# Source rows gathered in list order beside the counting sort, carried by its scatter and loaded plainly in the first attention; one reciprocal per head there; one list stage instead of two

## The chip, the cores and the metric

The kernel runs on one core of one Trainium2 chip. The metric is the device time of one execution in microseconds (us). The core's engines run programs of their own and meet at semaphores: TensorE (PE in the profile, PEld for its weight loads), VectorE (DVE), ScalarE (ACT), GpSimd (POOL) and SyncE (SP). Transfers are issued by SP, ACT or POOL and carried by 16 DMA engines; the indirect ones, whose rows are picked by a list of indices, are all issued by POOL.

## The reference

The graph has 50,000 nodes with 128 features and 25,000 edges. Four layers follow each other, each with a residual and a layer norm. What matters here is the first, a graph attention, whose edges are grouped by their source (`row`):

```
al = einsum('nhd,hd->nh', h, att_l);  ar = einsum('nhd,hd->nh', h, att_r)     # h = (x @ W.T) by 8 heads of 16
alpha = exp(leaky(al[row] + ar[col])) * pos[col]
rowsum = segment_sum(alpha, row);  inv = 1.0 / rowsum + 1e-16
out = segment_sum((alpha * inv[row])[:, :, None] * h[col], row)
x = layernorm(x + out)
```

The later layers (two gated convolutions, a second attention with a feed-forward net, three mean aggregations) group the edges by target; the change leaves them as they are.

## The kernel before

The edges are taken in 49 blocks of 4 tiles of 128 edges (`EDGE_BLOCKS`, `TB`), the nodes in 98 blocks of 512. The program is a row of phases, with a barrier between them:

- `setup` loads weights and lists and turns the edge lists into tiles (`payload`: four words per edge, which are key, other end, weight and a zero; list 0 has the source as its key, list 1 the target).
- `sort_edges` is a counting sort of both lists. In the **counting** half DVE writes one-hot rows of each key (`oh_part`, L449, and `oh_col`, L402), and PE adds them up. In the **placing** half PE, ACT and DVE find each edge's rank and so its place, and POOL scatters the edge's four words to it in `sorted_dram` (L613: 4 tiles, 2 lists, 49 blocks, 392 scatters of 128 rows). Beside both halves the phase normalises all nodes of x: SP loads a block (`load_x`, L362) into one of four slots `xv`, DVE takes statistics, ACT normalises, and SP stores the result (L366) and the rows with their node value behind them (`xa`, `rows_with_vec`, L368). `load_x` waits until the store from four blocks earlier has landed, and in SP's order that store stands right ahead of it.
- `sorted_lists` runs once per list: three loads of the sorted words (shifted by -1, 0 and +1 rows), DVE compares neighbours, PE turns the columns into index tiles (`at_key`, `at_other`, `at_end`), and the second run also works out inverse degrees.
- `attend_layer0` is the first attention. Per block POOL gathers the sources' rows of x (`xs_rows`, L794, four DMAs) and the others' rows (`xd_rows`, L798, four), 6 blocks ahead in a ring of 8, and scatters the results (L806, four). SP writes zeros for later phases (L825). The order on PE, DVE and ACT is written out by `edge_steps`: in step n, PE does `turn_out(n-2)`, `turn_rows(n)`, `products(n)`; DVE does `find_offset(n-3)`, `statistics(n-2)`, `add_up(n-1)`, `rectify(n)`. A number behind each is how many blocks it lags.
- The other phases follow.

Two waits set a loop over blocks in the first attention. In `products`, the product `p_nv` may not be written before the running sum over the block before has read the bank that it shares (`p_alpha` is `p_nv`):

```
if later(b, 1):
    pe.wait_ge(asum_done, b)          # products: ahead of p_nv
...
dve.wait_ge(z_done, b + 1)            # rectify: behind p_nv and p_z on PE
```

so each step passes from the scan `asum` (L948, DVE) to `p_nv` and `p_z` (L856, L862, L863, PE), to `rectify` (L969, L973, DVE), and through DVE's own list to the next `asum`.

## Time and profile before

| what | us |
|---|---|
| median of 3 runs (lowest, highest) | 6360.39 (6356.05, 6360.62) |
| the profiled execution's own time | 6367.25 |
| its span, from the first to the last instruction | 6365.5 |
| busy in it: PE, DVE, ACT, POOL | 4288.2, 4265.6, 2959.8, 4201.4 |

The profiled execution is 6.9 us above the median of the other runs, and some 2 us of its time lie outside its span. The busy times are sums over phases that are limited by different engines, so none of them can be read as the bound of the whole; each phase has to be looked at by itself. The phases that are changed lie one behind the other in the first quarter of the span.

### The profile page before, as it was taken

The numbers are of one execution on the slowest core, as the hardware profiler recorded it, in microseconds if no ns is written. First come the engines' busy times: TensorE is split into PE (matmuls) and PEld (weight loads), VectorE is DVE, ScalarE is ACT, GpSimd is POOL, SyncE is SP. The second block draws the span as 40 slices with busy tenths as digits, with TensorE's granted clock in tenths as the row PEclk, the third lists the DMA queues.
The fourth block names the chain that finished last, engine by engine and source line by source line (L and its number), as shares of the span: only waits on it lengthen the run. The fifth ranks groups of instructions, "written<-read, shape, count | busy, mean of one in ns | idle before, by whom it ended". The sixth has DMA issues, their size and how long they took to land. (4 is left out here: it accounts for less than half of the span.)

```text
span 6365.5 us, 84629 instructions
## 1 busy us (share of the span) xinstructions
PE 4288.2 (67%) x17991; PEld 2603.1 (41%) x17991; DVE 4265.6 (67%) x12951; ACT 2959.8 (46%) x6470; POOL 4201.4 (66%) x4624
## 2 busy tenths in 40 slices
PE   4688734444788788655888869999766566645520
PEld 1244323332555455333555544444444344434410
DVE  7999967777444566697888858888622244445568
ACT  3466624444343344476333338888633233322247
POOL 0077757777777777533777756666577777777766
PEclk7699967777899899899999989999888788888975
DMA  4455456554777788798222212222366588878889
GB/s 131 155 134 129 126 186 180 169 180 121 208 208 208 248 281 278 263 370 306 89 88 86 87 61 98 102 102 101 117 181 181 158 271 253 254 258 300 302 282 335
DMA packets 839329, 1206.87 MB, mean 190 GB/s; under 512 B 126937, under 2 KB 433128, under 8 KB 838932
## 3 DMA queue, kind: packets, MB, share of 16 engines
q1 hardware_dynamic: 712768, 955.48, 46.7%
q0 software_dynamic: 122304, 245.49, 12.9%
q8 instruction: 133, 2.18, 0.1%
q10 hardware_dynamic: 3910, 1.98, 0.1%
q14 instruction: 214, 1.75, 0.1%
HBM read 750.91 MB, written 452.10 MB: 189 GB/s over the span
## 5 line engine op out<-in xcount | busy, mean ns | idle before, releaser
L613 POOL DMA_INDIRECT sorted<-payload,sort_place x392 | 382.3, 975 | 418.6 <-DVE sort_place L508 304.8
L1042 POOL DMA_INDIRECT sage_rows<-pair,at_other x392 | 390.5, 996 | 143.4 <-issue 115.8
L1141 PE MATMUL sage_p_m<-sage_ut,all_w 128*128 128x512 f32 x588 | 369.9, 715 | 151.2 <-DVE sage_ot L1252 147.2
L1050 POOL DMA_INDIRECT pair<-sage_y,at_pair x392 | 391.1, 998 | 119.4 <-issue 117.6
L1176 ACT ACTIVATE sage_ut<-sage_p_t 128x512 f32<-128x512 f32 x294 | 177.1, 602 | 518.3 <-PE sage_p_t L1127 512.3
L1930 PE MATMUL ffn_p_h<-ffn_xt,Wf 128*128 128x512 f32 x784 | 403.3, 597 | 3.0 <-ACT ffn_xt L1960 3.0
L1938 PE MATMUL ffn_p_f<-ffn_hidden,Wf 128*128 128x512 f32 x784 | 399.8, 592 | 0.0
L1252 DVE TENSOR_SCALAR sage_ot<-sage_p_m,vec 128x512 f32<-128x512 f32 x196 | 146.3, 747 | 339.8 <-PE sage_p_m L1141 337.2
L1967 ACT ACTIVATE ffn_hidden<-ffn_p_h,vec 128x512 f32<-128x512 f32 x392 | 268.4, 685 | 143.7 <-PE ffn_p_h L1930 143.7
L1240 DVE SCALAR_TENSOR_TENSOR conv_prod<-conv_p_m,vec,conv_gate 128x512 f32<-128x512 f32 x196 | 146.9, 750 | 257.7 <-ACT conv_gate L1182 143.1
L1842 POOL TENSOR_TENSOR ffn_rstd<-ffn_shifted,neg_half 128x4 f32<-128x4 f32 x294 | 297.1, 1010 | 23.1
L547 PE MATMUL sort_look<-sort_base,sort_oh_turned 128*128 128x391 f32 x784 | 311.1, 520 | 0.0
L1127 PE MATMUL sage_p_t<-ident,sage_h 128*128 128x128 f32 x784 | 146.5, 318 | 234.4 <-DVE sage_h L1232 234.4
L847 PE MATMUL layer_p_s<-ident,layer_xs_rows 128*128 128x128 f32 x196 | 51.7, 415 | 361.8 <-DMA layer_xd_rows<-rows_with_vec,at_other 361.8
L1162 ACT ACTIVATE sage_y<-sage_p_y,inverse_degrees 128x128 f32<-128x128 f32 x588 | 168.1, 368 | 263.3 <-PE sage_p_y L1115 243.3
L1840 POOL TENSOR_TENSOR ffn_shifted<-ffn_mv,eps 128x4 f32<-128x4 f32 x294 | 58.5, 199 | 301.9 <-DVE ffn_mv L1871 301.4
L1182 ACT ACTIVATE conv_gate<-conv_p_m,vec 128x512 f32<-128x512 f32 x196 | 134.8, 688 | 239.7 <-PE conv_p_m L1138 239.7
L1042 POOL DMA_INDIRECT conv_rows<-pair,at_other x196 | 197.1, 1006 | 71.6 <-issue 58.8
L1352 POOL DMA_INDIRECT sums<-layer_y,at_end x196 | 192.7, 983 | 75.8 <-issue 59.1
L794 POOL DMA_INDIRECT layer_xs_rows<-in_x,at_key x196 | 187.6, 957 | 81.4 <-issue 53.6
L1344 POOL DMA_INDIRECT layer_xs_rows<-x,at_other x196 | 191.6, 978 | 74.3 <-issue 57.9
L1050 POOL DMA_INDIRECT by_target<-sage_y,at_end x196 | 197.3, 1007 | 60.5 <-issue 58.5
(320 smaller groups left out, 14486.1 us busy)
## 6 DMA issues: line engine op xcount, KB each, us to landing
sage_a<-pair SPq DMA_DIRECT2D x196, 512.0 KB
pair<-layer_zeros SPq DMA_DIRECT2D x98, 512.0 KB
conv_a<-pair SPq DMA_DIRECT2D x98, 512.0 KB
pair<-sage_yo SPq DMA_DIRECT2D x196, 256.0 KB
sage_same<-same SPq DMA_DIRECT2D x147, 256.0 KB
rows_with_vec<-sort_xv SPq DMA_DIRECT2D x97, 264.0 KB, 3.4
x<-sort_xn SPq DMA_DIRECT2D x98, 256.0 KB, 3.2
sort_key_row<-keys SPq DMA_DIRECT2D x98, 256.0 KB
```

The costliest lines, as they stand in the source:

```text
L547: pe.matmul(look[w][:, j % 2, 0:NCOL], oh_turned[w][:, j % 2, :], base[w][:, j % 2, :], start=True, stop=True).then_inc(looked[w], 1)
L613: pool.indirect_dma_start(out=k.sorted_dram[w][:, :], out_offset=bass.IndirectOffsetOnAxis(ap=place[w][:, s, j:j + 1], axis=0), in_=k.payl ...
L794: pool.indirect_dma_start(out=xs_rows[:, b % RING, j * D:(j + 1) * D], out_offset=None, in_=x, in_offset=bass.IndirectOffsetOnAxis(ap=k.at ...
L1042: pool.indirect_dma_start(out=rows[:, b % RING, j * W:(j + 1) * W], out_offset=None, in_=source[0:NPAD, :], in_offset=bass.IndirectOffsetO ...
L1050: pool.indirect_dma_start(out=ends[:, :], out_offset=bass.IndirectOffsetOnAxis(ap=at_ends[:, t:t + 1], axis=0), in_=y[:, b % 4, j * D:(j + ...
L1141: pe.matmul(p_m[0][:, :], k.W[f"fc{node[1]}1"] if gated else node[1], ut[:, q % 4, :], start=True, stop=True).then_inc(m0_done, 1)
L1344: pool.indirect_dma_start(out=rows[:, b % RING, j * D:(j + 1) * D], out_offset=None, in_=source[0:NPAD, :], in_offset=bass.IndirectOffsetO ...
L1352: pool.indirect_dma_start(out=target[:, :], out_offset=bass.IndirectOffsetOnAxis(ap=k.at_end[1][:, t:t + 1], axis=0), in_=y[:, b % 4, j * ...
L1842: pool.tensor_tensor(rstd[i][:, s, :], shifted[i][:, s, :], k.neg_half[:, :], ALU.pow).then_inc(rstd_done[i], 1)
L1930: pe.matmul(p_h[:, c % 2, :], k.W["Wf1"][:, c * D:(c + 1) * D], xt[:, s, :], start=True, stop=True).then_inc(h_done, 1)
L1938: ins = pe.matmul(p_f[:, s % 2, :], k.W["Wf2"][:, c, :], hidden[:, s % 2, c, :], start=c == 0, stop=c == 3)
L1967: act.activation(hidden[:, s % 2, c, :], p_h[:, c % 2, :], ACT.Gelu, bias=k.col_of(f"bf1_{c}")).then_inc(gelu_done, 1)
```

## The change

Five things are changed.

1. In the counting half POOL gathers x's row for each edge, in the order of the unsorted list (`fetch`, 196 indirect DMAs), into four slots `with_row`; SP puts each block by in a table `source_rows` in DRAM (`put_rows_by`). SP's loop there is now written out instead of being a loop with registers. Three memsets go from DVE to POOL, the one of `xv` to fewer columns, and the load of `node_vec` goes from SP's queue to ACT's.
2. In the placing half SP loads the block back (`take_rows_back`), ACT copies the four words behind the row, and list 0's scatter carries 132 words per edge instead of 4. POOL waits for both before a block's first scatter.
3. The two list stages become one. List 0's words now lie in rows of 132, so they are fetched by loads whose runs are one edge's 16 bytes (`load_window`, one half on SP, one on ACT).
4. The first attention loads the sources' rows with one plain DMA per block on SP (`load_xs`), four blocks ahead; POOL's four gathers go.
5. There, the reciprocal over 128x512 elements and the product behind it leave `add_up`. PE picks one column per head and edge out of `asum` (`p_sum`, 128x32 per block), and DVE does the small reciprocal and multiplies the turned block by it in place, in `statistics`.

```diff
+XR = D + 4
...
-            sp.wait_ge(cleared, 3)
-            sp.dma_start(nv[:, 0:LAST * TB].rearrange("p (b j) -> p b j", j=TB),
-                         node_vec[0:LAST * BLK].rearrange("(b p j) -> p b j", p=P, j=TB)).then_inc(nv_in, 16)
-            sp.dma_start(nv[0:FULL, LAST * TB:NODE_BLOCKS * TB], node_vec[LAST * BLK:N].rearrange("(p j) -> p j", j=TB)).then_inc(nv_in, 16)
+            sp.wait_ge(cleared, 2)
+
+            def put_rows_by(b):
+                sp.wait_ge(fetched[b % 4], (b // 4 + 1) * (16 * TB))
+                sp.dma_start(block_rows(k.source_rows, b), with_row[:, b % 4, :, 0:D]).then_inc(put_by[b % 4], 16)
+
+            def take_rows_back(b, s, turn):
+                if b >= 4:
+                    sp.wait_ge(sent[0][b % 2], ((b - 4) // 2 + 1) * (16 * TB))
+                sp.dma_start(with_row[:, s, :, 0:D], block_rows(k.source_rows, b)).then_inc(row_back[s], 16)
 
             def counting(b, s, turn):
                 beside(load_x, 0, False)(b, s, turn)
                 beside(store_x, 3, False)(b, s, turn)
+                if b >= 3:
+                    put_rows_by(b - 3)
 
             def placing(b, s, turn):
                 two_slots(load_keys)(b, s, turn)
+                take_rows_back(b, s, turn)
                 beside(load_x, 0, True)(b, s, turn)
                 beside(store_x, 3, True)(b, s, turn)
 
-            run_blocks(sp, EDGE_BLOCKS, counting, 4)
+            all_blocks(EDGE_BLOCKS, counting, 4)
+            for b in range(EDGE_BLOCKS - 3, EDGE_BLOCKS):
+                put_rows_by(b)
+            for q in range(4):
+                sp.wait_ge(put_by[q], 16 * len(range(q, EDGE_BLOCKS, 4)))
...
-            dve.memset(xv[:, :, :], 0.0).then_inc(cleared, 1)
-            dve.memset(tail[:, :], 0.0).then_inc(cleared, 1)
-            dve.memset(nv[:, :], 0.0).then_inc(cleared, 1)
...
+            act.wait_ge(nv_clear, 1)
+            act.dma_start(nv[:, 0:LAST * TB].rearrange("p (b j) -> p b j", j=TB),
+                          node_vec[0:LAST * BLK].rearrange("(b p j) -> p b j", p=P, j=TB)).then_inc(nv_in, 16)
+            act.dma_start(nv[0:FULL, LAST * TB:NODE_BLOCKS * TB], node_vec[LAST * BLK:N].rearrange("(p j) -> p j", j=TB)).then_inc(nv_in, 16)
...
+                    if j == 0:
+                        if b >= 4:
+                            act.wait_ge(sent[0][b % 2], ((b - 4) // 2 + 1) * (16 * TB))
+                        act.copy(with_row[:, b % 4, :, D:XR], k.payload[0][:, b * TB:b * TB + TB, :]).then_inc(words_in, 1)
...
+            pool.memset(nv[:, :], 0.0).then_inc(nv_clear, 1)
+            pool.memset(xv[:, :, :].rearrange("p q (j c) -> p q j c", c=XA)[:, :, :, D:XA], 0.0).then_inc(cleared, 1)
+            pool.memset(tail[:, :], 0.0).then_inc(cleared, 1)
+
+            def fetch(b):
+                if b >= 4:
+                    pool.wait_ge(put_by[b % 4], b // 4 * 16)
+                pool.nop(nofuse=True)
+                for j in range(TB):
+                    t = b * TB + j
+                    pool.indirect_dma_start(out=with_row[:, b % 4, j, 0:D], out_offset=None, in_=x,
+                                            in_offset=bass.IndirectOffsetOnAxis(ap=k.at_key[0][:, t:t + 1], axis=0)).then_inc(fetched[b % 4], 16)
+
+            pool.wait_ge(source_known, 1)
+            for b in range(EDGE_BLOCKS):
+                fetch(b)
...
+                    if w == 0:
+                        pool.wait_ge(row_back[b % 4], b // 4 * 16 + 16)
+                        pool.wait_ge(words_in, b + 1)
                     pool.nop(nofuse=True)
                     for j in range(TB):
+                        what = with_row[:, b % 4, j, :] if w == 0 else k.payload[w][:, b * TB + j, :]
                         pool.indirect_dma_start(out=k.sorted_dram[w][:, :], out_offset=bass.IndirectOffsetOnAxis(ap=place[w][:, s, j:j + 1], axis=0),
-                                                in_=k.payload[w][:, b * TB + j, :], in_offset=None).then_inc(sent[w][s], 16)
+                                                in_=what, in_offset=None).then_inc(sent[w][s], 16)
...
+        def load_window(eng, h):
+
+
+            rows = k.sorted_words[0]
+            of = slice(h * HALF * P, (h + 1) * HALF * P)
+            eng.dma_start(window[:, h, 1:P + 1, :], rows[1 + of.start:1 + of.stop, :].rearrange("(t p) w -> t p w", p=P)).then_inc(loaded[0], 16)
+            eng.dma_start(window[:, h, 0, :], rows[of, :].rearrange("(t p) w -> t p w", p=P)[:, 0, :]).then_inc(loaded[0], 16)
+            eng.dma_start(window[:, h, P + 1, :], rows[2 + of.start:2 + of.stop, :].rearrange("(t p) w -> t p w", p=P)[:, P - 1, :]).then_inc(loaded[0], 16)
...
+            columns(1)
+            dve.wait_ge(ready[1], 1)
+            dve.wait_ge(counted, 1)
+            for h in range(2):
+                dve.tensor_tensor_scan(run[:, h, :], same[1][:, h, :], k.ones[0:HALF, 0:P], 0.0, ALU.mult, ALU.add).then_inc(counted, 1)
+                dve.tensor_tensor_scan(whole[:, h, :], same[1][:, h, :], none[:, :], 1.0, ALU.mult, ALU.add).then_inc(counted, 1)
+            dve.tensor_scalar(resets[:, :, :], same[1][:, :, :], 1.0, BIG, ALU.subtract, ALU.mult).then_inc(resets_ready, 1)
+            take_columns(1)
+            columns(0)
+            take_columns(0)
...
-        osum = ps("osum", [P, 2, 512])
+        p_sum = ps("p_sum", [P, 512])[:, 0:TB * HEADS]
...
-                    pool.wait_ge(v_done, b - RING + 1)
                 pool.nop(nofuse=True)
-                for j in range(TB):
-                    t = b * TB + j
-                    pool.indirect_dma_start(out=xs_rows[:, b % RING, j * D:(j + 1) * D], out_offset=None, in_=x,
-                                            in_offset=bass.IndirectOffsetOnAxis(ap=k.at_key[0][:, t:t + 1], axis=0)).then_inc(rows_in[b % RING], 16)
...
+            def load_xs(b):
+                if b >= RING:
+                    sp.wait_ge(v_done, b - RING + 1)
+                sp.dma_start(xs_rows[:, b % RING, :].rearrange("p (j c) -> p j c", j=TB),
+                             k.sorted_dram[0][1 + b * BLK:1 + (b + 1) * BLK, 0:D].rearrange("(j p) c -> p j c", p=P)).then_inc(xs_in[b % RING], 16)
+
+            for b in range(4):
+                load_xs(b)
             sp.wait_ge(zeros_set, 1)
-            edge_steps([(0, load)])
+            for b in range(EDGE_BLOCKS):
+                load(b, b % 4, b // 4)
+                if b + 4 < EDGE_BLOCKS:
+                    load_xs(b + 4)
...
-                pe.wait_ge(out_done, b + 1)
+                pe.wait_ge(osum_done, b + 1)
+                pe.wait_ge(asum_done, b + 1)
                 if later(b, 1):
                     pe.wait_ge(v_done, b)
                 for j in range(TB):
-                    ins = pe.transpose(p_o[:, j * P:(j + 1) * P], out[:, s % 2, j * P:(j + 1) * P], k.ident[:, :])
+                    pe.matmul(p_sum[:, j * HEADS:(j + 1) * HEADS], asum[:, s % 2, j * P:(j + 1) * P], first_of_head, start=True, stop=True)
+                for j in range(TB):
+                    ins = pe.transpose(p_o[:, j * P:(j + 1) * P], osum[:, s % 2, j * P:(j + 1) * P], k.ident[:, :])
...
+                dve.reciprocal(inv[:, :], p_sum).then_inc(inv_done, 1)
+                dve.wait_ge(inv_done, b + 1)
+                by_head = p_o[:, :].rearrange("p (g c) -> p g c", c=HID)
+                dve.scalar_tensor_tensor(by_head, inv[:, :].rearrange("p (g c) -> p g c", c=1).to_broadcast([P, TB * HEADS, HID]), 1e-16, by_head,
+                                         ALU.add, ALU.mult).then_inc(scaled, 1)
+                dve.wait_ge(scaled, b + 1)
...
-                dve.wait_ge(asum_done, b + 1)
-                if later(b, 1):
-                    dve.wait_ge(out_done, b)
-                dve.reciprocal(inv[:, :], asum[:, s % 2, :]).then_inc(inv_done, 1)
-                dve.wait_ge(inv_done, b + 1)
-                dve.wait_ge(osum_done, b + 1)
-                if later(b):
-                    dve.wait_ge(turned_out, b - 1)
-                dve.scalar_tensor_tensor(out[:, s % 2, :], inv[:, :], 1e-16, osum[:, s % 2, :], ALU.add, ALU.mult).then_inc(out_done, 1)
...
-    k.sorted_dram = [dram(f"sorted{i}", (EPAD + 2, 4)) for i in range(2)]
+    k.sorted_dram = dram("sorted0", (EPAD + 2, XR)), dram("sorted1", (EPAD + 2, 4))
+    k.sorted_words = k.sorted_dram[0][:, D:XR], k.sorted_dram[1][:, :]
+    k.source_rows = dram("source_rows", (EPAD, D))
...
-        for which in range(2):
-            sorted_lists(nc, k, which)
+        sorted_lists(nc, k)
```

On POOL, the program from the sort to the first attention begins as follows before: 392 scatters of the sort, two list stages with a barrier (ISA) behind each, and then eight gathers per block.

```order
L613 DMA sorted<-payload,sort_place 25090x4 x392
L621 UNCONDITIONAL_BRANCH
L70 ISA
L665 UNCONDITIONAL_BRANCH
L667 IOTA lists_spare 98x256
L746 UNCONDITIONAL_BRANCH
...
L794 DMA layer_xs_rows<-in_x,at_key 128x128 x4
L798 DMA layer_xd_rows<-rows_with_vec,at_other 128x132 x4
L806 DMA x<-layer_y,at_end 75264x128 x4
```

And in the changed kernel:

```order
L630 MEMSET sort_nv 128x392
L631 MEMSET sort_xv 128x16x4
L632 MEMSET sort_tail 128x528
L640 DMA sort_with_row<-in_x,at_key 128x128 x196
L656 DMA sorted<-sort_with_row,sort_place 25090x132 x4
L656 DMA sorted<-payload,sort_place 25090x4 x4
...
L870 DMA layer_xd_rows<-rows_with_vec,at_other 128x132 x24
L878 DMA x<-layer_y,at_end 75264x128 x4
L870 DMA layer_xd_rows<-rows_with_vec,at_other 128x132 x4
```

The 196 gathers of the sources' rows have moved from the attention to the start of the sort, ahead of the scatters.

On DVE, one step of the first attention from `statistics` to the end of `add_up`, before:

```order
L924 TENSOR_TENSOR layer_v<-layer_p_o,layer_xs_rows 128x512
L929 BN_STATS layer_stats<-layer_v 128x6 x4
L936 BN_AGGR layer_mv<-layer_stats 128x2 x4
L941 TENSOR_TENSOR layer_p_nv<-layer_ex,layer_p_nv 128x512
L944 TENSOR_TENSOR layer_p_h<-layer_p_nv,layer_h 128x512
L948 SCALAR_TENSOR_TENSOR layer_asum<-layer_same,layer_asum,layer_p_nv 128x512
L953 SCALAR_TENSOR_TENSOR layer_osum<-layer_same,layer_osum,layer_p_h 128x512
L958 RECIPROCAL layer_inv<-layer_asum 128x512
L963 SCALAR_TENSOR_TENSOR layer_out<-layer_inv,layer_osum 128x512
```

The same in the changed kernel:

```order
L1011 RECIPROCAL layer_inv<-layer_p_sum 128x32
L1014 SCALAR_TENSOR_TENSOR layer_p_o<-layer_inv,layer_p_o 128x512
L1019 TENSOR_TENSOR layer_v<-layer_p_o,layer_xs_rows 128x512
L1024 BN_STATS layer_stats<-layer_v 128x6 x4
L1031 BN_AGGR layer_mv<-layer_stats 128x2 x4
L1036 TENSOR_TENSOR layer_p_nv<-layer_ex,layer_p_nv 128x512
L1039 TENSOR_TENSOR layer_p_h<-layer_p_nv,layer_h 128x512
L1043 SCALAR_TENSOR_TENSOR layer_asum<-layer_same,layer_asum,layer_p_nv 128x512
L1046 SCALAR_TENSOR_TENSOR layer_osum<-layer_same,layer_osum,layer_p_h 128x512
```

The reciprocal and its product stood behind `asum` and stand ahead of it now, in the smaller form.

On SP, one block of the counting half and the first of the placing half, in the written-out part of its program, before (names in brackets are semaphores that the row waits for; two names of `setup` stand for semaphores of the sort that use the same numbers):

```order
L362 DMA sort_xv<-in_x 128x4x128 [waits sort_stored0]
L366 DMA x<-sort_xn 128x512 [waits sort_xn_done]
L368 DMA rows_with_vec<-sort_xv 128x528 [waits sort_nv_kept]
L376 DMA sort_key_row<-keys 128x512 [waits setup_pads_set]
L376 DMA sort_key_row<-keys 128x512 [waits setup_iota_done]
L362 DMA sort_xv<-in_x 128x4x128 [waits sort_stored1]
```

And in the changed kernel:

```order
L370 DMA x<-sort_xn 128x512 [waits sort_xn_done]
L372 DMA rows_with_vec<-sort_xv 128x528 [waits sort_nv_kept]
L387 DMA source_rows<-sort_with_row 512x1x128 [waits sort_fetched1]
L387 DMA source_rows<-sort_with_row 512x1x128 [waits sort_fetched2]
L387 DMA source_rows<-sort_with_row 512x1x128 [waits sort_fetched3]
L387 DMA source_rows<-sort_with_row 512x1x128 [waits sort_fetched0]
L380 DMA sort_key_row<-keys 128x512 [waits sort_put_by3,sort_put_by2,setup_pads_set,sort_put_by1,sort_put_by0]
L380 DMA sort_key_row<-keys 128x512 [waits setup_iota_done]
L392 DMA sort_with_row<-source_rows 128x4x128
L366 DMA sort_xv<-in_x 128x4x128 [waits sort_stored1]
```

The load of the first key rows now stands behind the landing of all stores of the fetched rows, and one such store stands in each block between the store of `rows_with_vec` and the next `load_x`.

## Rows read from the trace of the kernel before

**Rows 1.** Four stretches: length; busy of PE, PEld, DVE, ACT, POOL; clock; DMA share; GB/s.

```profile
40.00:282.00 242.00, 136.57 (x389) 40.07 (x388) 221.08 (x1256) 98.16 (x287) 0.00 (x0) 0.60 0.47 156
300.00:804.00 504.00, 397.67 (x1534) 199.73 (x1533) 473.12 (x2497) 330.56 (x1059) 382.20 (x392) 0.97 0.52 129
813.00:848.00 35.00, 5.50 (x20) 2.91 (x20) 15.23 (x45) 0.00 (x0) 0.71 (x2) 0.50 0.27 83
848.00:1604.00 756.00, 344.42 (x1274) 245.18 (x1274) 543.04 (x932) 325.00 (x537) 562.12 (x588) 0.72 0.57 171
```

**Rows 2.** Groups by line, first attention, POOL: busy, mean ns, idle before.

```profile
L794 POOL DMA_INDIRECT layer_xs_rows<-in_x,at_key x187 | 179.1, 958 | 57.0 <-issue 51.2 <-PE layer_p_nv L856 5.8
L798 POOL DMA_INDIRECT layer_xd_rows<-rows_with_vec,at_other x188 | 177.4, 943 | 57.3 <-issue 57.0 <-ACT layer_y L877 0.3
```

**Rows 3.** SP's waits in the counting half (us, times, longest).

```profile
SPq L362 <- DMA rows_with_vec<-sort_xv: 128.4, 45, 4.8
```

**Rows 4.** POOL's waits in placing (us, times, longest).

```profile
POOL sorted L613 <- DVE sort_place L508: 7.7, 24, 0.7
```

**Rows 5.** Timeline (start, then duration) of DVE, an early step of the first attention.

```profile
902.63 0.68 DVE L969 TENSOR_SCALAR layer_small<-layer_p_z 128x512 f32<-128x512 f32 x1
...
904.24 0.68 DVE L924 TENSOR_TENSOR layer_v<-layer_p_o,layer_xs_rows 128x512 f32<-128x512 f32 x1
...
907.54 1.27 DVE L948 TENSOR_TENSOR_SCAN layer_asum<-layer_same,layer_asum,layer_p_nv 128x512 f32<-128x512 f32 x1
...
909.90 3.33 DVE L958 RECIPROCAL layer_inv<-layer_asum 128x512 f32<-128x512 f32 x1
...
913.87 0.68 DVE L969 TENSOR_SCALAR layer_small<-layer_p_z 128x512 f32<-128x512 f32 x1
```

**Rows 6.** Timeline of PE, two early steps of the first attention.

```profile
885.85 2.08 PE L856 MATMUL layer_p_nv<-ident,layer_xd_rows 128*128 128x128 f32 x8 [0.67 <-DVE layer_asum L948]
...
889.42 1.91 PE L863 MATMUL layer_p_z<-layer_xd,all_w 128*128 128x512 f32 x2
...
902.87 0.60 PE L839 MATMUL layer_p_o<-ident,layer_out 128*128 128x128 f32 x4
...
908.87 2.08 PE L856 MATMUL layer_p_nv<-ident,layer_xd_rows 128*128 128x128 f32 x8 [4.53 <-DVE layer_asum L948]
...
912.10 1.02 PE L863 MATMUL layer_p_z<-layer_xd,all_w 128*128 128x512 f32 x2
```

**Rows 7.** Timeline of PE in the second attention: four matmuls that pick columns.

```profile
3188.28 0.95 PE L1410 MATMUL layer_p_k<-ident,layer_ssum 128*128 128x8 f32 x8
```

**Rows 8.** Second attention, one line: a 128x32 reciprocal, ns min/median/max.

```profile
L1556 DVE RECIPROCAL layer_inv<-layer_den x49: 324/327/329, 3034.9 to 3753.1; 128x32 f32<-128x32 f32 x49
```

**Rows 9.** Timeline: first and last L969; the next phase's first gather.

```profile
868.93 0.69 DVE L969 TENSOR_SCALAR layer_small<-layer_p_z 128x512 f32<-128x512 f32 x1 [19.55 <-PE layer_p_z L863]
...
1568.12 0.69 DVE L969 TENSOR_SCALAR layer_small<-layer_p_z 128x512 f32<-128x512 f32 x1 [4.93 <-PE layer_p_z L863]
...
1604.02 0.98 POOL L1042 DMA_INDIRECT conv_rows<-x,at_other  x1 [11.95 <-POOLq L71]
```

**Rows 10.** DMA issues of counting, then of placing: count, KB, us to landing.

```profile
rows_with_vec<-sort_xv SPq DMA_DIRECT2D x46, 264.0 KB, 3.3
...
rows_with_vec<-sort_xv SPq DMA_DIRECT2D x49, 264.0 KB, 4.1
```

**Rows 11.** Timeline of placing: scatters beside eight one-hots.

```profile
525.56 1.95 DVE L402 TENSOR_SCALAR sort_oh_col<-col_iota,sort_kcol 128x391 f16<-128x391 f16 x8
...
527.06 1.04 POOL L613 DMA_INDIRECT sorted<-payload,sort_place  x1 [0.30 <-issue]
```

**Rows 12.** DMA packets in us 36 to 46, which hold the load of `node_vec`.

```profile
DMA packets 13564, 0.72 MB, mean 72 GB/s; under 512 B 12552, under 2 KB 13564, under 8 KB 13564
```

**Rows 13.** Groups by line, counting, DVE: the two kinds of one-hots.

```profile
L402 DVE TENSOR_SCALAR sort_oh_col<-col_iota,sort_kcol 128x391 f16<-128x391 f16 x392 | 99.3, 319 | 0.0
L449 DVE TENSOR_SCALAR sort_oh_part<-row_iota,sort_kpart 128x128 f16<-128x128 f16 x392 | 70.9, 245 | 0.1
```

More of the change, by code:

```diff
@@ L621, in sort_edges, with sorted_lists, pair @@
         block.__exit__(None, None, None)
-def sorted_lists(nc, k, which):
-    table = k.sorted_dram[which]
-    with phase(nc, f"lists{which}") as (sb, ps, sem):
-        words = sb("words", [HALF, 3, 2, P, 4])
-        same = sb("same", [HALF, 2, P])
-        resets = sb("resets", [HALF, 2, P])
-        is_end = sb("is_end", [HALF, 2, P])
-        spare = sb("spare", [HALF, 2, P])
-        diff = sb("diff", [HALF, 2, P])
-        idx = sb("idx", [HALF, 3, 2, P])
+def sorted_lists(nc, k):
+    BOTH = range(2)
+    with phase(nc, "lists") as (sb, ps, sem):
+        def pair(name, shape):
+            return [sb(f"{name}{w}", shape) for w in BOTH]
+        words = sb("words", [HALF, 3, 2, P, 4])
+        window = sb("window", [HALF, 2, P + 2, 4])
+        key, key_before, key_behind = ((window[:, :, i:i + P, 0], words[:, (1, 0, 2)[i], :, :, 0]) for i in (1, 0, 2))
+        other, edge_weight = words[:, 0, :, :, 1], words[:, 0, :, :, 2]
+        same, is_end, diff = (pair(n, [HALF, 2, P]) for n in ("same", "is_end", "diff"))
+        weight = sb("weight", [HALF, 2, P])
+        idx = pair("idx", [HALF, 3, 2, P])
+        resets, spare = sb("resets", [HALF, 2, P]), sb("spare", [HALF, 2, P])
         run, whole, inv = (sb(n, [HALF, 2, P]) for n in ("run", "whole", "inv"))
@@ L671, in _ @@
         def _(dve):
-            dve.wait_ge(loaded, 16 * 3)
-            key = words[:, 0, :, :, 0]
-            dve.tensor_tensor(same[:, :, :], key, words[:, 1, :, :, 0], ALU.is_equal).then_inc(ready, 1)
-            dve.tensor_copy(idx[:, 0], words[:, 0, :, :, 2]).then_inc(ready, 1)
-            dve.tensor_tensor(is_end[:, :, :], key, words[:, 2, :, :, 0], ALU.not_equal).then_inc(step, 1)
-            dve.wait_ge(spare_set, 1)
-            dve.tensor_tensor(diff[:, :, :], key, spare[:, :, :], ALU.subtract).then_inc(step, 1)
@@ new lines, in _ @@
+            dve.wait_ge(copied, 6)
+            dve.tensor_scalar(k.at_pair[:, :], k.at_end[1][:, :], 2, 1, ALU.mult, ALU.add).then_inc(copied, 1)
+            dve.wait_ge(into_turned, 1)
+            dve.tensor_copy(into[:, :], p_into[0:HALF, 0:2]).then_inc(inverted_from, 1)
+            dve.wait_ge(inverted_from, 1)
+            for h in range(2):
+                dve.scalar_tensor_tensor(run[:, h, :], whole[:, h, :], into[:, h:h + 1], run[:, h, :], ALU.mult, ALU.add).then_inc(inverted_from, 1)
@@ L721, in _ @@
+            dve.wait_ge(inverted_from, 3)
+            for h in range(2):
+                dve.reciprocal(inv[:, h, :], run[:, h, :]).then_inc(inverted, 1)
+            for h in range(2):
+                dve.wait_ge(inv_turned, h + 1)
+                dve.tensor_copy(k.inv[:, h * HALF:(h + 1) * HALF], pt[:, h, 0:HALF]).then_inc(copied, 1)
         @block.tensor
         def _(pe):
[L723 removed]
             n = 0
[L725 to L730 removed]
@@ new lines, in _ @@
+            pe.wait_ge(counted, 6)
+            for i, of in enumerate((run, whole)):
+                for h in range(2):
+                    ins = pe.transpose(p_ends[0:1, i, h * HALF:(h + 1) * HALF], of[:, h, P - 1:P], k.ident[0:HALF, 0:HALF])
+            ins.then_inc(ends_turned, 1)
+            pe.wait_ge(carried, 2)
+            for h in range(2):
+                ins = pe.transpose(p_into[0:HALF, h:h + 1], carry[:, h * HALF:(h + 1) * HALF], k.ident[0:1, 0:1])
+            ins.then_inc(into_turned, 1)
@@ L746, in sorted_lists @@
+            pe.wait_ge(copied, 10)
+            for h in range(2):
+                pe.wait_ge(inverted, h + 1)
+                pe.transpose(pt[:, h, 0:HALF], inv[:, h, :], k.ident[0:HALF, 0:HALF]).then_inc(inv_turned, 1)
         block.__exit__(None, None, None)
@@ L762, in attend_layer0 @@
         same, v, y = (ring(n, 4) for n in ("same", "v", "y"))
-        xs, xd, asum, out = (ring(n) for n in ("xs", "xd", "asum", "out"))
-        small, leaky, ex, h, inv = (one(n) for n in ("small", "leaky", "ex", "h", "inv"))
+        xs, xd, asum, osum = (ring(n) for n in ("xs", "xd", "asum", "osum"))
+        small, leaky, ex, h = (one(n) for n in ("small", "leaky", "ex", "h"))
+        inv = sb("inv", [P, TB * HEADS])
         stats, mv = sb("stats", [P, 4, TB, 6]), sb("mv", [P, 4, TB, 2])
```

160 lines of the change are left out of this document (74 added, 86 removed).

## The prediction

> **What bounds the kernel now.** I split the span by phase first, since busy shares over the whole mix phases with different limits. Four stretches are changed [rows 1]: counting (242 us for 49 blocks, 4.94 each; DVE 91% busy, POOL idle), placing (504 us; POOL's 392 scatters), lists (35 us, nearly all latency) and the first attention (756 us; no engine looks full, POOL is 74% busy). Then I read who waits for whom. In the attention each indirect DMA keeps POOL for 0.96 us, and 57.0 us of idle over 187 of them, 0.30 each, follow by themselves [rows 2]: 1.26 us per DMA. Twelve per block make 15.1 us, 49 blocks 741 us, which is the phase. POOL's issue is the bound, and DVE's 543 us and PE's 344 us are cover. In counting two loops run at nearly the same pace: DVE's one-hots and statistics, and SP's ring, in which each `load_x` waits for the store just ahead of it to land, 128.4 us in 45 waits, 2.85 each [rows 3]. In placing POOL waits for DVE only 7.7 us [rows 4], so its 392 x 1.26 = 494 us are the stretch.
>
> **The attention: POOL stops being the bound.** With the four `xs_rows` gathers gone, POOL needs 8 x 1.26 = 10.1 us per block. Whether the block takes that depends on the loop that goes through DVE and PE, so I rebuild it from an early step, when gathered rows lay ready. Counted from the start of L969 at 902.63, `statistics` begins at +1.61, `asum` ends at 907.54 + 1.27, which is +6.18, and only then may `p_nv` start, at +6.24 [rows 5, 6]. From there to the end of `p_z` it is 912.10 + 1.02 - 908.87 = 4.25 us; in the step at 885.85 it is 889.42 + 1.91 - 885.85 = 5.48 [rows 6]. I take 4.75, a little under the middle. In this window the old reciprocal (3.33) and its product run [rows 5], beside PE; the whole step is 11.24 us.
>
> The change takes them out of that shadow and puts smaller work in front of `asum`, where nothing covers it. (a) `turned_out` comes later: four picking matmuls like the second attention's, 0.95 us [rows 7], stand ahead of the transposes, whose end at 902.87 + 0.60 was +0.84 [rows 6]; it becomes about +2.05 with the order's gaps, so DVE waits some 0.4. (b) The 128x32 reciprocal, 0.33 [rows 8], with 0.04 for the wait on itself. (c) The product in place over 128x512: no row has this operand form; the nearest of its size are L924 at 0.68 from below and the scan at 1.27 from above [rows 5]. I take 0.70, since only the scan carries a value from element to element, and 0.04 for a wait. `statistics` proper then begins at 3.16 instead of 1.61, so `asum` ends at 6.18 + 1.55 = 7.73, and the step is 7.73 + 0.06 + 4.75 = 12.5 us. That is longer than 11.24, although DVE's sum per block falls by some 3.0 us (3.33 less 0.33; the products cancel), and it is above POOL's 10.1: the loop becomes the bound, not POOL.
>
> The phase: the first step starts when the first rows land; four gathers fewer bring it from 868.93 to 863.9 [rows 9]. Of 48 steps the first two have no `statistics`, 10.8 each by the same sum; 46 take 12.5. That is 597 us. From the last L969 the tail is 9.0 to the end of the second scan, 1.6 for picks and transposes, 6.8 for reciprocal, product, statistics, root and normalising, 5.0 for four scatters and 11.95 to the next phase's first gather [rows 9]: 34.4. So the next phase starts at 1495 instead of 1604.02 [rows 9]: **-109 us**, against -221 if POOL's 10.1 set the pace. The plain loads of `xs_rows` are covered: SP issues them four blocks ahead, and the DMA share over the phase is 0.57 [rows 1]; uncovered they would cost a landing, 3 to 4 us [rows 10], once per block.
>
> **Counting: 196 gathers and 49 stores come in.** Gathers at 1.26 make 5.05 us per block against 4.94, so POOL's new work doesn't quite fit beside DVE's even if nothing collides. What collisions cost shows in placing: where eight one-hots cover a scatter fully, it takes 1.04 instead of 0.96 us [rows 11], so 1.34 apart, 5.36 per block: +0.42 x 49 = 21 us. Independently SP's ring slows: in placing the same store lands after 4.1 us, in counting after 3.3 [rows 10]. Up to 0.8 per block from that, less about 0.3 for the loop's register instructions, which are gone; the two bounds overlap, and I take 23 us for both. At the end SP must put by the last block, wait for its landing and only then load key rows, which before were under way earlier: +5 (one landing and an issue, less DVE's work on the counts). **+28 us**, between 0 (all of it hidden) and 55 (the full 0.8 behind POOL's pace).
>
> The Trainium skill speaks against this part: in "SBUF — State Buffer", section "Who interferes with whom", a VectorE operation in a 2-port mode holds a port pair that GpSimd needs, and the other blocks fully. By rows the 392 wider one-hots cost a scatter at most 0.08 us, which disagrees for them; the other 392 (`oh_part`) never run beside POOL in this trace, so no run here shows them. Were POOL locked out for those, the sum would be that of the second rival below.
>
> **Placing**: 49 blocks with two more semaphores for POOL and one more small copy on ACT; the load back and the larger scatters lie beside it at a DMA share of 0.52 [rows 1]. Gathers of 528-byte rows take POOL 943 ns, no more than 512-byte ones [rows 2]. **+4 us**, from 0 to 15. **Lists**: one barrier, one set of first loads and one of DVE's passes go. But list 0's words now are 25,088 runs of 16 bytes; 12,552 packets of that kind fit into 10 us [rows 12], so 16 to 20 us with a landing, about 22 from the start, and DVE's second pass, the turns and the chain of inverse degrees behind it, 11 us: 33 against 35 [rows 1]. **-2 us**, from -12 (the runs half as long) to +17 (twice).
>
> **The sum.** -109 + 28 + 4 - 2 = -79. The profiled execution's 6367.25 becomes 6288; it stands 6.9 above the median of the runs, so the forecast is **6281 us**.
>
> **Rivals.** *POOL stays the bound* (0.12): the product in place and the picks hide, PE's part falls to 3.6 because rows are always there, and the step is 10.1: 46 x 2.4 = 110 less, 6171. For it speaks that PE's granted clock was at 0.72 of 2.4 GHz over the phase [rows 1], between its two levels, with long idle stretches that would shrink; against it that all the early steps, with rows ready, were near 11.3. *POOL is held up by the one-hots* (0.09): this is the slower side. If no descriptor work passes during `oh_part` (70.9 of 242 us [rows 13]), the gathers take 247 / 0.71 = 349 us instead of some 265, and the time is 6365; if `oh_col` blocks too (170 us in all), 247 / 0.30 = 830, and 6850. It decides from a gather spacing of 1.75 us on, where 79 us more are lost. Against it is [rows 11]. *The attention's transfers become the bound* (0.11): zeros for later phases, 1.5 MB per block, are issued by the queue that now carries the sources' rows. In 12.5 us instead of 15.1 the share would rise from 0.57 to some 0.7; if loads come late by 1 us per block the time is 6330. For it: SP's queue is in order; against it: four blocks of lead.
>
> **How the numbers follow.** The forecast with its own bounds has 0.65: the step between 11.7 (no wait for `turned_out`, PE 4.25) and 13.3 (the product nearer the scan), -37 to +37; sorting -28 to +27; lists -10 to +19. Together, not all at one end, 6215 to 6335. The range for eight in ten is 6195 to 6345. POOL as the bound lies below it, the locked port above. Faster by over 0.2%, which is about what a measurement of this kernel can tell from no change: 0.88; within 0.2%: 0.05; slower by over 0.2%: 0.07, nearly all of it the second rival.
>
> **What would show it.** In the profile of the changed kernel: L1053 to L1053 in the attention 12.5 us, with `p_z` waited for by DVE (some 3 us per step) and POOL waiting for `y`; `p_nv` starting as `asum` ends; L640 spaced 1.3 us; first scatter near 328 instead of 300; lists near 33 us. A step of 10.1 with POOL unbroken, a spacing of L640 above 1.7, or an attention in which PE waits for `xs_rows` would make the prediction wrong.

## The result: 0.3% faster, a quarter of the forecast

| | before | changed |
|---|---|---|
| median of 7 runs each (lowest, highest), us | 6359.73 (6354.8, 6364.74) | 6340.37 (6332.81, 6354.15) |
| the profiled execution (its span), us | 6367.25 (6365.5) | 6354.15 (6352.4) |

The ratio is 0.997, with a 95% interval of 0.996 to 0.998: faster by 19 us, where 79 were forecast. The time lies just inside the stated range. The profiled executions are 7.5 and 13.8 us above their medians, so between the two profiles only 13 us show. They divide as follows; a phase is counted from its first indirect DMA to the next one's.

| stretch | before | changed | difference | forecast |
|---|---|---|---|---|
| start to the first scatter (setup, counting) | 300.4 | 333.3 | +32.9 | +28 |
| first to the end of the last scatter (placing) | 503.7 | 508.2 | +4.5 | +4 |
| to the attention's first gather (lists) | 44.9 | 41.9 | -3.0 | -2 |
| attention, to the next phase's first gather | 755.1 | 701.3 | **-53.8** | **-109** |
| everything behind it (code unchanged) | 4761.5 | 4767.7 | +6.2 | 0 |

Three of the four changed stretches came out within 5 us of their terms. The attention gave half of what was forecast, and that is 55 of the 60 us that are missing in the four changed rows together. How close the first row came says little, as profiles of the same code differ there: the first scatter came at 300.4, 301.0 and 293.0 us in the three versions that keep the counting half of the kernel before, and at 330.3 to 336.6 in the five that have the whole changed one. The last row holds no change: in the profiles of the eight experiments, none of which edits it, it lay between 4754 and 4767.

### The profile page after: what moved, and what is told of

The parts are those of the page before. It is cut to its first block and busy times, and to the rows that moved or that the text cites. A ratio compares the mean times of both kernels' runs of the same rounds, so it can differ in the third digit from the quotient of the medians.

```text
span 6352.4 us, 85224 instructions
## 1 busy us (share of the span) xinstructions
PE 4351.4 (69%) x18381; PEld 2629.5 (41%) x18381; DVE 4129.5 (65%) x12945; ACT 2960.6 (47%) x6519; POOL 4265.6 (67%) x4626
## 5 line engine op out<-in xcount | busy, mean ns | idle before, releaser
L878 POOL DMA_INDIRECT x<-layer_y,at_end x196 | 192.2, 981 | 249.2 <-ACT layer_y L966 201.3
L945 PE MATMUL layer_p_nv<-ident,layer_xd_rows 128*128 128x128 f32 x392 | 101.5, 441 | 240.6 <-DVE layer_asum L1043 240.6
L640 POOL DMA_INDIRECT sort_with_row<-in_x,at_key x196 | 215.4, 1099 | 63.3 <-issue 56.2
L870 POOL DMA_INDIRECT layer_xd_rows<-rows_with_vec,at_other x196 | 188.1, 960 | 91.8 <-issue 59.4
L656 POOL DMA_INDIRECT sorted<-sort_with_row,sort_place x196 | 192.8, 984 | 81.7 <-issue 58.6
```

Of the source, the lines that this page charges most:

```text
L640: pool.indirect_dma_start(out=with_row[:, b % 4, j, 0:D], out_offset=None, in_=x, in_offset=bass.IndirectOffsetOnAxis(ap=k.at_key[0][:, t: ...
L656: pool.indirect_dma_start(out=k.sorted_dram[w][:, :], out_offset=bass.IndirectOffsetOnAxis(ap=place[w][:, s, j:j + 1], axis=0), in_=what, ...
L878: pool.indirect_dma_start(out=k.x1[:, :], out_offset=bass.IndirectOffsetOnAxis(ap=k.at_end[0][:, t:t + 1], axis=0), in_=y[:, b % 4, j * D: ...
```

## The profile after

Busy time by stretch, the counterpart of [rows 1] (length, then PE, PEld, DVE, ACT, POOL, granted clock, DMA share, GB/s; the first now reaches to the last gather):

```profile
40.00:311.00 271.00, 148.44 (x407) 44.64 (x408) 229.86 (x1264) 101.37 (x296) 209.66 (x191) 0.60 0.76 229
333.00:841.00 508.00, 399.13 (x1534) 200.45 (x1533) 472.38 (x2497) 334.52 (x1106) 388.12 (x392) 0.96 0.66 177
841.00:883.00 42.00, 4.22 (x18) 2.63 (x18) 13.47 (x42) 0.00 (x0) 0.82 (x2) 0.50 0.65 48
883.00:1585.00 702.00, 421.07 (x1666) 285.37 (x1666) 406.24 (x932) 319.67 (x537) 380.61 (x393) 0.74 0.59 184
```

In the attention no engine is full any more: POOL, 74% busy before, is at 54%, DVE at 58%, PE at 60%. A phase in which nobody is full is set by a chain, and the waits there (engine, line, what it waits for: us, times, longest) show which:

```profile
PE layer_p_nv L945 <- DVE layer_asum L1043: 240.6, 48, 5.3
DVE layer_small L1053 <- PE layer_p_z L952: 224.2, 49, 14.4
POOL x L878 <- ACT layer_y L966: 201.3, 49, 14.1
```

PE waits 5.0 us per step for DVE's `asum`, DVE then waits 4.4 us for PE's `p_z`, and POOL waits for the result. None of them waits for `xs_rows`. POOL's own groups, which answer to [rows 2], have nearly the same prices as there, 0.98 and 0.96 us, and the idle time stands ahead of the scatters:

```profile
L878 POOL DMA_INDIRECT x<-layer_y,at_end x196 | 192.2, 981 | 249.2 <-ACT layer_y L966 201.3 <-issue 47.9
L870 POOL DMA_INDIRECT layer_xd_rows<-rows_with_vec,at_other x196 | 188.1, 960 | 91.8 <-issue 59.4 <-POOLq L72 32.4
```

The first and last L1053 and the next phase's first gather, as in [rows 9]:

```profile
898.28 0.69 DVE L1053 TENSOR_SCALAR layer_small<-layer_p_z 128x512 f32<-128x512 f32 x1 [14.38 <-PE layer_p_z L952]
...
1549.04 0.69 DVE L1053 TENSOR_SCALAR layer_small<-layer_p_z 128x512 f32<-128x512 f32 x1 [4.41 <-PE layer_p_z L952]
...
1584.70 0.99 POOL L1126 DMA_INDIRECT conv_rows<-x,at_other  x1 [12.33 <-POOLq L72]
```

48 steps in 650.8 us are 13.56 each, and the median is 13.65. Before they were 14.57 on the mean. One step on DVE, as in [rows 5]:

```profile
1111.88 0.69 DVE L1053 TENSOR_SCALAR layer_small<-layer_p_z 128x512 f32<-128x512 f32 x1 [4.41 <-PE layer_p_z L952]
...
1114.14 0.36 DVE L1011 RECIPROCAL layer_inv<-layer_p_sum 128x32 f32<-128x32 f32 x1 [0.57 <-PE layer_p_o L927]
1114.54 0.70 DVE L1014 SCALAR_TENSOR_TENSOR layer_p_o<-layer_inv,layer_p_o 128x512 f32<-128x512 f32 x1
1115.27 0.69 DVE L1019 TENSOR_TENSOR layer_v<-layer_p_o,layer_xs_rows 128x512 f32<-128x512 f32 x1
...
1118.68 1.27 DVE L1043 TENSOR_TENSOR_SCAN layer_asum<-layer_same,layer_asum,layer_p_nv 128x512 f32<-128x512 f32 x1
...
1125.53 0.69 DVE L1053 TENSOR_SCALAR layer_small<-layer_p_z 128x512 f32<-128x512 f32 x1 [4.41 <-PE layer_p_z L952]
```

And the part of the same step that lies on PE, as in [rows 6]:

```profile
1120.00 2.08 PE L945 MATMUL layer_p_nv<-ident,layer_xd_rows 128*128 128x128 f32 x8 [5.03 <-DVE layer_asum L1043]
1121.87 1.91 PE L951 MATMUL layer_p_z<-layer_xs,all_w 128*128 128x512 f32 x2
1123.58 1.92 PE L952 MATMUL layer_p_z<-layer_xd,all_w 128*128 128x512 f32 x2
1125.29 1.19 PE L955 MATMUL layer_p_h<-layer_xd,all_w 128*128 128x512 f32 x2
```

Both `p_z` matmuls take 1.91 us, the time at the lower of the clock's two levels, 1.2 GHz (the granted clock is 0.50 from us 1120.0 to 1125.5); at 2.4 GHz the same form takes 1.02 [rows 6]. From `p_nv` to the end of `p_z` it is 1123.58 + 1.92 - 1120.00 = 5.49 to 5.50 us, and that length stands in 45 of the 49 steps. In the kernel before the same piece had a mean of 4.04 and was above 5.4 in two steps only.

In the counting half, POOL's gathers, the two kinds of one-hots (compare [rows 13]), the first gather, and the way from the last one to the first scatter:

```profile
L640 POOL DMA_INDIRECT sort_with_row<-in_x,at_key x195 | 214.2, 1099 | 62.9 <-issue 55.8 <-DMA source_rows<-sort_with_row 7.1
```

```profile
L419 DVE TENSOR_SCALAR sort_oh_col<-col_iota,sort_kcol 128x391 f16<-128x391 f16 x400 | 103.2, 321 | 0.0
L463 DVE TENSOR_SCALAR sort_oh_part<-row_iota,sort_kpart 128x128 f16<-128x128 f16 x392 | 74.4, 267 | 0.0
```

```profile
33.02 1.20 POOL L640 DMA_INDIRECT sort_with_row<-in_x,at_key  x1 [0.41 <-issue]
...
310.39 0.95 POOL L640 DMA_INDIRECT sort_with_row<-in_x,at_key  x1 [0.30 <-issue]
333.27 1.25 POOL L656 DMA_INDIRECT sorted<-sort_with_row,sort_place  x1 [21.93 <-DVE sort_place L522]
```

POOL's gathers follow each other almost without a wait that the profile names (7.1 us in all), so POOL sets the pace there; a gather keeps it for 1.10 us on the mean, not 0.96.

## The experiments

The **theory** (A): a step of the attention is DVE's part to the end of `asum` and then `p_nv` and `p_z` on PE at the lower clock, because PE stands idle ahead of them in every step. The **rivals**: transfers or POOL's queue set the step and PE merely follows (B); the smaller reciprocal relieves an engine that counts (C); the order on PE would bring its gain without the loads (D). For the counting half, POOL's pace (P) stands against SP's ring (S). Ratios are to the kernel before, from runs on the same chip; that kernel's median was 6359.73 beside the changed kernel, 6372.88 beside the next four runs and 6357.82 beside the other four. A step is the median of 48, where nothing else is said.

| run | ratio (95%) | median, us | step, us |
|---|---|---|---|
| changed kernel | 0.997 (0.996 to 0.998) | 6340.37 | 13.65 |
| filled4 | 0.9765 (0.9748 to 0.9781) | 6221.96 | 10.91 |
| z_first | 0.972 (0.9704 to 0.9737) | 6193.43 | 10.24 |
| big_reciprocal | 0.9813 (0.9796 to 0.9829) | 6254.58 | 11.37 (mean 11.53) |
| before_small_reciprocal | 0.9997 (0.9988 to 1.0007) | 6370.89 | 14.58 (mean) |
| before_z_first | 1.0006 (0.9996 to 1.0016) | 6359.05 | - |
| z_first_big_reciprocal | 0.9828 (0.9811 to 0.9844) | 6246.55 | 11.35 |
| fetch_alone | 0.9971 (0.9961 to 0.9981) | 6342.48 | - |
| put_by_alone | 0.99 (0.9883 to 0.9916) | 6295.38 | - |

**filled4**: more work for PE, and nothing taken away.

```diff
+        p_spare = ps("p_spare", [P, 512])
...
                 ins.then_inc(rows_turned, 1)
+                for _ in range(4):
+                    pe.matmul(p_spare[:, :], k.W["attLW"], xs_rows[:, b % RING, :], start=True, stop=True)
```

> The changed kernel with four more matmuls of 128x512 on TensorE, into a bank that nobody reads, between the turning of the rows and the wait for the running sum. Theory A (a step of the attention is VectorE's part up to the end of asum, 8.07 us, and then p_nv and p_z at TensorE's lower level, 5.49 us, because TensorE stood idle for 5.0 us ahead of them): the idle time is filled, p_nv to the end of p_z falls to about 3.4 us, the step from 13.65 to about 11.6 us, and the time by 48 x 2.05 = 98 us to about 6242. Rival B (the step is set by transfers or by GpSimd's queue, and TensorE only follows): the step stays at 13.65 and the time at 6340, or rises where the extra work holds p_nv up.

PE in one step of it:

```profile
1203.67 3.60 PE L942 MATMUL layer_p_spare<-layer_xs_rows,all_w 128*128 128x512 f32 x8
1208.86 1.16 PE L948 MATMUL layer_p_nv<-ident,layer_xd_rows 128*128 128x128 f32 x8 [1.59 <-DVE layer_asum L1046]
1209.86 1.02 PE L954 MATMUL layer_p_z<-layer_xs,all_w 128*128 128x512 f32 x2
1210.72 1.02 PE L955 MATMUL layer_p_z<-layer_xd,all_w 128*128 128x512 f32 x2
```

With 3.6 us of matmuls whose result nobody reads, PE's wait ahead of `p_nv` is 1.59 us instead of 5.03, and `p_nv` to the end of `p_z` falls from 5.49 to 1210.72 + 1.02 - 1208.86 = 2.88 us. `p_nv` gains too (2.08 to 1.16), which the expectation had left out, so the step fell by 2.74 instead of 2.05. The granted clock in the steady part of the phase, first of the changed kernel, then here:

```profile
990.00:1550.00 560.00, 353.50 (x1397) 238.52 (x1396) 339.09 (x780) 269.31 (x452) 308.00 (x317) 0.75 0.59 181
```

```profile
990.00:1400.00 410.00, 350.65 (x1588) 212.42 (x1589) 309.59 (x711) 244.74 (x409) 289.10 (x299) 1.00 0.78 236
```

From 0.75 to 1.00, while the share of the DMA engines rises from 0.59 to 0.78 and holds nothing up. Rival B falls. The Trainium skill describes the pattern in "TensorE: Matmul & The Clock Gate", section "HAM oscillation — how this bites in real kernels": a loop whose waits leave TensorE idle in each round gets its matmuls slow in each round. There the wait is for DMA, here for another engine; the trace agrees, with 5.49 against 2.88 us.

**z_first**: the loop through PE is cut.

```diff
             def products(b, s, turn):
+                pe.wait_ge(x_ready, b + 1)
+                if later(b, 1):
+                    pe.wait_ge(leaky_done, b)
+                pe.matmul(p_z[:, :], k.W["attLW"], xs[:, s % 2, :], start=True, stop=False)
+                pe.matmul(p_z[:, :], k.W["attRW"], xd[:, s % 2, :], start=False, stop=True).then_inc(z_done, 1)
                 if later(b, 1):
                     pe.wait_ge(asum_done, b)
...
                 ins.then_inc(nv_done, 1)
-                pe.wait_ge(x_ready, b + 1)
...
-                pe.matmul(p_z[:, :], k.W["attRW"], xd[:, s % 2, :], start=False, stop=True).then_inc(z_done, 1)
```

> The changed kernel with p_z ahead of p_nv in TensorE's order, so that p_z no longer waits for asum of the block before. Theory A: the loop asum, p_nv, p_z, rectify is cut; what is left is VectorE's own sum of about 8.7 us per block with a wait for the picked columns of 1 to 2 us, and GpSimd's eight DMAs, 10.1 us. The step falls to between 10.1 and 10.9 us, the attention by 48 x 3.1 = about 150 us, the time to about 6190 (6170 to 6210). Rival B (transfers or GpSimd's queue): the step stays above 12 us and the time above 6265.

Two rows of DVE and two of POOL, which is now unbroken:

```profile
1207.44 0.69 DVE L1053 TENSOR_SCALAR layer_small<-layer_p_z 128x512 f32<-128x512 f32 x1 [0.23 <-PE layer_p_z L946]
...
1210.47 0.36 DVE L1011 RECIPROCAL layer_inv<-layer_p_sum 128x32 f32<-128x32 f32 x1 [1.33 <-PE layer_p_o L927]
```

```profile
1208.25 0.97 POOL L878 DMA_INDIRECT x<-layer_y,at_end  x1 [0.30 <-issue]
1209.52 0.99 POOL L870 DMA_INDIRECT layer_xd_rows<-rows_with_vec,at_other  x1 [0.30 <-issue]
```

DVE's wait for `p_z` is 0.23 us instead of 4.41, and POOL's eight DMAs, 0.30 apart, make the step of 10.24: the bound is POOL again, as the first rival of the prediction had it, but only in this order. The attention takes 543.7 us. This version beats both kernels.

**before_z_first**: the same edit in the kernel before.

> The kernel before with p_z ahead of p_nv in TensorE's order and nothing else. Theory A: without the change GpSimd's twelve DMAs per block, 15.1 us, hold the attention, so cutting the loop through TensorE brings nothing: within 15 us of the kernel before. Rival D (the order of p_z and p_nv brings its gain by itself, whatever the loads): faster by 100 us or more.

Nothing moved: 1.0006. The gain of the order exists only behind the loads of this change. Rival D falls.

**big_reciprocal**: the change with its reciprocal part undone.

```diff
             def statistics(b, s, turn):
                 dve.wait_ge(turned_out, b + 1)
-                dve.reciprocal(inv[:, :], p_sum).then_inc(inv_done, 1)
...
             def add_up(b, s, turn):
...
+                dve.reciprocal(inv[:, :], asum[:, s % 2, :]).then_inc(inv_done, 1)
...
+                dve.scalar_tensor_tensor(out[:, s % 2, :], inv[:, :], 1e-16, osum[:, s % 2, :], ALU.add, ALU.mult).then_inc(out_done, 1)
```

> The changed kernel with the reciprocal part undone: the reciprocal over 128x512 and its product stand behind the scans again, beside TensorE's products, and no columns are picked. Theory A: the sources' plain loads keep their whole gain and the step is that of the early steps of the kernel before, 6.2 + 0.06 + 4.25 to 5.49, that is 10.5 to 11.8 us against 13.65, so 90 to 150 us less than the changed kernel: 6190 to 6250. Rival C (the smaller reciprocal relieves VectorE, which is the bound): slower than the changed kernel by about 3 us per block, 6480.

One step of DVE, from the first scan to the next `small`:

```profile
1211.06 1.27 DVE L1031 TENSOR_TENSOR_SCAN layer_asum<-layer_same,layer_asum,layer_p_nv 128x512 f32<-128x512 f32 x1
1212.25 1.27 DVE L1036 TENSOR_TENSOR_SCAN layer_osum<-layer_same,layer_osum,layer_p_h 128x512 f32<-128x512 f32 x1
1213.42 3.33 DVE L1041 RECIPROCAL layer_inv<-layer_asum 128x512 f32<-128x512 f32 x1
1216.79 0.69 DVE L1046 SCALAR_TENSOR_TENSOR layer_out<-layer_inv,layer_osum 128x512 f32<-128x512 f32 x1
1217.91 0.69 DVE L1052 TENSOR_SCALAR layer_small<-layer_p_z 128x512 f32<-128x512 f32 x1 [0.44 <-PE layer_p_z L946]
```

DVE works through a reciprocal nine times as long and waits 0.44 us for `p_z` where the changed kernel waits 4.41. The kernel is faster by 1.6 points: in the order that the change kept, its reciprocal part costs about 100 us (0.997 less 0.9813, of 6360), and the other parts alone gain 118 (6372.88 less 6254.58). Of the 2.0 us per step (13.56 less 11.53, both means), 0.6 is a shorter way from `p_nv` to the end of `p_z`, 4.85 on the mean against 5.42.

**z_first_big_reciprocal**: both edits.

> The changed kernel with p_z ahead of p_nv and the reciprocal part undone. Theory A: with the loop cut there is no shadow left beside TensorE, and VectorE's own sum counts: 8.7 us, less 1.1 for the small reciprocal and its product, plus 4.0 for the large one and its product, 11.7 us with the gaps, against 10.24 with the small one. Slower than the run z_first by 48 x 1.5 = 70 us: ratio to before about 0.983. Rival C (the large reciprocal costs nothing in any order): the same as z_first, ratio 0.972.

One step of DVE, from `small` to `small`, without a wait for `p_z`:

```profile
1204.39 0.68 DVE L1052 TENSOR_SCALAR layer_small<-layer_p_z 128x512 f32<-128x512 f32 x1
...
1215.74 0.68 DVE L1052 TENSOR_SCALAR layer_small<-layer_p_z 128x512 f32<-128x512 f32 x1
```

The ratio was 0.983 as expected, though with a step of 11.35 and not 11.7: with the loop cut, DVE's sum counts, and the small reciprocal is worth 1.1 us per step. That is 53 us of attention (596.7 against 543.7); the two ratios differ by 69, each known to some 10. The reciprocal's sign hangs on the loop. The order's gain hangs on the reciprocal in turn: with the large one the ratio is 0.9813 in the old order and 0.9828 in the new, no gain that shows, and only with the small one does it fall from 0.997 to 0.972.

**before_small_reciprocal**: the reciprocal part alone, on the kernel before.

> The kernel before with the reciprocal part of the change alone: one reciprocal per head behind picked columns; the sources' rows are still gathered in the attention. Theory A: GpSimd's twelve DMAs, 15.1 us per block, stay the bound and cover a loop of 13.65 us: no change, 6360 within 15 us. Rival C (VectorE's sum per block counts): 48 x 3 = about 144 us faster, 6215.

The ratio is 0.9997: POOL's 15.1 us per block cover the reciprocal either way. Rival C falls for the kernel before; for the changed one it holds only once the loop is cut.

**fetch_alone** and **put_by_alone**: the two halves of the new work in counting.

```diff
# fetch_alone
-                sp.dma_start(with_row[:, s, :, 0:D], block_rows(k.source_rows, b)).then_inc(row_back[s], 16)
+                sp.dma_start(with_row[:, s, :, 0:D], block_rows(x, b)).then_inc(row_back[s], 16)
...
-                if b >= 3:
-                    put_rows_by(b - 3)
...
-                sp.wait_ge(put_by[q], 16 * len(range(q, EDGE_BLOCKS, 4)))
+                sp.wait_ge(fetched[q], 16 * TB * len(range(q, EDGE_BLOCKS, 4)))
...
-                    pool.wait_ge(put_by[b % 4], b // 4 * 16)
+                    pool.wait_ge(fetched[b % 4], b // 4 * (16 * TB))
```

> The changed kernel without the stores of the fetched rows in the counting half; the placing half loads rows of x in their own order instead, so the sources' rows are not the right ones. Theory P (the counting half goes at the pace of GpSimd's gathers, 1.40 us apart because they run beside VectorE's one-hots): first scatter at 326 to 332 us instead of 333, time 2 to 7 us below the changed kernel. Rival S (SP's ring, lengthened by the stores, sets the pace): first scatter below 312 us, time 20 us or more below it.

```diff
# put_by_alone
             def put_rows_by(b):
-                sp.wait_ge(fetched[b % 4], (b // 4 + 1) * (16 * TB))
...
+            pool.memset(with_row[:, :, :, :], 0.0).then_inc(cleared, 1)
...
-            for b in range(EDGE_BLOCKS):
-                fetch(b)
```

> The changed kernel without the gathers in the counting half; the stores put zeros by. Theory P: counting falls back to VectorE's pace with SP's somewhat slower ring, first scatter at 300 to 312 us instead of 333, time 20 to 33 us below the changed kernel. Rival S: first scatter above 322 us, time within 10 us of the changed kernel.

The first scatter of the one, and of the other:

```profile
329.87 1.26 POOL L652 DMA_INDIRECT sorted<-sort_with_row,sort_place  x1 [19.36 <-DVE sort_place L518]
```

```profile
292.70 1.21 POOL L654 DMA_INDIRECT sorted<-sort_with_row,sort_place  x1 [257.69 <-DVE sort_place L521]
```

And that of before_z_first, whose counting half is word for word that of the kernel before:

```profile
293.01 1.20 POOL L613 DMA_INDIRECT sorted<-payload,sort_place  x1 [289.80 <-DVE sort_place L508]
```

Without the gathers the first scatter comes 40.6 us earlier than in the changed kernel, and the ratio falls from 0.997 to 0.99, which is 45 us. So the gathers cost all of it, and theory S falls. Both go further than theory P expected (a scatter at 300 to 312, and 20 to 33 us). But 292.7 is not ahead of the kernel before, whose counting half ended at 293.0 in one profile and at 301.0 in another; why profiles of the same code differ by 8 us is open.

Without the stores the gain that P expected, 2 to 7 us, does not show: the ratio is 0.9971 against 0.997, and a first scatter 3.4 us earlier lies within what profiles of the same code differ by. What does show is the handover: the first scatter waits 19.4 us behind the last gather, and 21.3 to 22.4 in the five versions with the stores. So they cost some 2 us there, and nothing else of theirs is seen.

## Why the prediction missed

**The step that failed** is the term "from there to the end of `p_z`": 4.75 us was taken, "a little under the middle" of 4.25 and 5.48 [rows 6]. It measured 5.49 in 45 of 49 steps, 0.74 more. The two rows were read rightly, and taking a middle between them was the error, since they are not the ends of a spread but two mixes of PE's clock levels. In the kernel before the steps were uneven (11 to 17 us), and PE's idle time lay elsewhere: ahead of `turn_rows`, for gathered rows, and hardly ever ahead of `p_nv` (us 870 to 1590):

```profile
PE layer_p_s L847 <- DMA layer_xd_rows<-rows_with_vec,at_other: 345.7, 45, 10.8
PE layer_p_nv L856 <- DVE layer_asum L948: 17.1, 6, 4.6
```

So PE had the turning of the rows to do between the idle time and `p_nv`, and the piece took 3.35 to 5.49. In the changed kernel the rows are there and the loop has no other bound, so nearly every step is alike: PE idles 5.0 us right ahead of `p_nv` and starts from the lower level. filled4 shows that the idle time is the cause: 2.88 us as soon as it is filled. Idle time there does not fix the level by itself, though. In big_reciprocal PE waits 4.4 us in the same place, the granted clock is 0.80, and the piece took 4.23 to 5.49, 4.85 on the mean:

```profile
PE layer_p_nv L939 <- DVE layer_asum L1031: 211.8, 48, 4.7
```

**The head of the step** was another 0.34 too small: `v` begins 3.39 us after L1053 and not 3.16 (the wait for the picks is 0.57, not 0.4; the reciprocal 0.36, not 0.33), and from there to the end of `asum` it is 4.68 and not 4.57. Together with 0.04 ahead of L1053 that is 13.65 - 12.54 = 1.1 us per step, and 46 steps make 51 of the attention's missing 55. The step lies above the prediction's own bounds for it, 11.7 to 13.3, and the time just inside its range only because that was drawn wider. The product in place, whose form no row had shown, took 0.70 as taken.

**Right**: that POOL stops being the bound, that the loop from `asum` through PE takes its place, and that the reciprocal's shadow is lost; `p_nv` starts 0.05 us after `asum` ends. big_reciprocal turned that argument into a price. The start (898.28 is 14.9 behind the first gather; 15.0 was forecast) and the tail (35.7, forecast 34.4) hold.

**Counting** came out near its term in part by luck. In the kernel before, DVE's one-hots of this half begin and end with these rows:

```profile
37.65 0.74 DVE L449 TENSOR_SCALAR sort_oh_part<-row_iota,sort_kpart 128x128 f16<-128x128 f16 x4
...
279.59 1.02 DVE L402 TENSOR_SCALAR sort_oh_col<-col_iota,sort_kcol 128x391 f16<-128x391 f16 x4
```

They run for 243.0 us, and the first scatter follows 19.7 later. In the changed kernel the gathers begin 4.6 us earlier than the one-hots did, run for 278.3 us, 35.3 more, and the scatter follows 21.9 later, 2.2 more. The forecast had +23 and +5 for the last two, and nothing for the earlier start. Its 23 us were for POOL's pace and SP's ring together, less 0.3 per block for register instructions that none of its rows shows; put_by_alone shows no part of SP's ring. POOL's own term was too small: gathers came 1.42 us apart on the mean and not 1.34.

That is the direction of the Trainium skill's page "SBUF — State Buffer", section "Who interferes with whom", by which VectorE in a 2-port mode and GpSimd lock each other out. By this trace a gather takes 0.95 us on the mean where no one-hot runs beside it (54 gathers), the same where only narrow ones do (25, none above 0.953), 1.16 where only wide ones do (26) and 1.21 where both do (91), up to 1.74. So the direction holds for the wide ones, which the forecast had held to cost 0.08 at most, from rows of placing, and not for the narrow ones, for which it had left the question open. Whether the wide ones run in such a mode no run here shows. It is far from a lock-out for all of their time, which would have given the spacings of 1.75 and more of the second rival.

**The rivals**: POOL as the bound did not come (13.65, not 10.1), nor did late transfers (no wait for `xs_rows`, and a DMA share of 0.78 did no harm in filled4).

## What to carry to other kernels

When a bound is taken away, the next one is often a chain in which every engine has slack: write out its pieces, and take those on TensorE at each of its two clock levels in turn, not at a mean of what an uneven loop showed. Work in the shadow of a wait is free only while the wait is there: moving a 3.3 us reciprocal off DVE cost time in one order and gained it in another. Look first for what the loop waits on without need: here `p_z` stood behind `p_nv` and so behind a sum of the block before, and exchanging the two brought 2.5%, but only once the loads were out of POOL's way, and only with the small reciprocal.
